# Two attention projections as float32r products of high and low halves

### Which function is being tuned?

```python
# layer 0: Wq 512x512, Wk and Wv 512x128; layer 1: wq, wk, wv 512x512; 32 query heads of 16
x = x + _layernorm(_L0_attn_ref(_layernorm(x), Wq, Wk, Wv, Wo))
x = x + _layernorm(_L0_ffn_ref(_layernorm(x), W, b, A, Bm, Wr))
x = x + _layernorm(_L1_attn_ref(_layernorm(x), wq, wk, wv, wo))
x = x + _layernorm(_L1_ffn_ref(...))
# inside an attention
q, k, v = x @ Wq, x @ Wk, x @ Wv          # the projection
q, k = rope(q), rope(k)
out = softmax(causal(q @ k.T / 4)) @ v @ Wo
```

### What was edited?

Both projections make their Q and K blocks, and layer 1 also its V tiles, as three float32r products each (high by high, high by low, low by high) in place of one float32 product. ScalarE makes the high halves of each weight block, of the columns and of the rotated parts; VectorE makes the low halves by subtraction. Weight halves are made anew for each block in a ring of three; columns have one buffer, and the transposes of the next chunk are issued around the last block of a chunk. Row statistics are made chunk by chunk. Layer 1's weights get their place and their load in the LoRA stage, layer 1's attention has one stack loaded early instead of three, GpSimd sets the other stacks' ones at the start of attention, and the loops of projection, output and LoRA stages are unrolled.

```diff
--- before.py
+++ after.py
...
@@ project @@
+    wide = VN == CH
+        rows = [sb(f"rows{t}", [P, HID]) for t in range(TPC)]
+        xh, xl = sb("x_high", [P, KT, CH], F32R), sb("x_low", [P, KT, CH], F32R)
+        if wide:
+            vh, vl = sb("v_high", [P, KT, CH], F32R), sb("v_low", [P, KT, CH], F32R)
+        else:
+            xT = sb("xT", [P, KT, CH])
+        wh = [sb(f"w_high{i}", [P, KT, P], F32R) for i in range(PART_RING)]
+        wl = [sb(f"w_low{i}", [P, KT, P], F32R) for i in range(PART_RING)]
...
-                load_weights(k, sp, 1, next_w, FRONT, next_w["front_loaded"])
-                load_weights(k, sp, 1, next_w, next_w["late"], next_w["late_loaded"])
...
@@ project, GpSimd: the row statistics of chunks 2 and 3 come behind n = 1 and 3 @@
@@ project, ScalarE @@
+            def weight_high(n):
+
+                if n >= PART_RING:
+                    act.wait_ge(proj_ready, n - PART_RING + 1)
+                nc.scalar.activation(wh[n % PART_RING][:, :, :], weight(n % QK), ACT.Copy).then_inc(wh_ready, 1)
+
+            def part_high(n):
+
+                i = n % PART_RING
+                act.wait_ge(rotated, n + 1)
+                if n >= PART_RING:
+                    act.wait_ge(parts_sent[i], sent(n))
+                nc.scalar.activation(parts[i][:, 0, :], straight[i][:, :], ACT.Copy).then_inc(high_ready, 1)
+
+            def normalize(c, t):
+
+                n = c * TPC + t
+                if c > 0:
+                    act.wait_ge(turned, n - TPC + 1)
+                nc.scalar.activation(rows[t][:, :], k.x[:, n, :], ACT.Identity, bias=s["shift"][:, n:n + 1],
+                                     scale=s["rstd"][:, n:n + 1]).then_inc(made, 1)
...
+            def high_columns(c, t):
+
+                n = c * TPC + t
+                act.wait_ge(turned, n + 1)
+                if c > 0:
+                    act.wait_ge(proj_ready, c * QK)
+                    act.wait_ge(v_ready, n - TPC + 1)
+                at = slice(t * P, (t + 1) * P)
+                bank = turn_bank[t % 2][:, :].rearrange("p (a n) -> p a n", a=KT)
+                if not wide:
+                    nc.scalar.activation(xT[:, :, at], bank, ACT.Copy).then_inc(columns_copied, 1)
+                nc.scalar.activation(xh[:, :, at], bank, ACT.Copy).then_inc(high_copied, 1)
...
+            act.wait_ge(w["front_loaded"], 16 * len(FRONT))
+            weight_high(0)
             act.wait_ge(s["rows_ready"], 1)
             for t in range(TPC):
-                act_normalize(k, act, r, s, 0, t)
-
-            def chunk(c, last):
-
-                if not first(c):
-                    act.wait_ge(v_ready, c * TPC)
-                for t in range(TPC):
-                    act_columns(k, act, r, c, t)
-                if first(c):
-                    act.wait_ge(s["rows_ready"], 2)
-                if not last:
+                normalize(0, t)
+            for t in range(2):
+                high_columns(0, t)
+            weight_high(1)
+            for t in range(2, TPC):
+                high_columns(0, t)
+            weight_high(2)
+            if wide:
+                for kt in range(0, KT, 2):
+                    nc.scalar.activation(vh[:, kt:kt + 2, :], w["v"][:, kt:kt + 2, :], ACT.Copy).then_inc(vh_ready, 1)
+            act.wait_ge(ones_ready, 1)
...
+                if n + PART_RING < N:
+                    weight_high(n + PART_RING)
+                if n > 0:
+                    part_high(n - 1)
+                for t in range(TPC - 1):
+                    if VALUES_BEHIND[t] == m - 1:
+                        copy_values(c, t)
+                if m == 0 and c > 0:
+                    copy_values(c - 1, TPC - 1)
+                if c + 1 < NCH and m < TPC:
+                    if m == 0:
+                        act.wait_ge(s["rows_ready"], c + 2)
+                    normalize(c + 1, m)
+                if c + 1 < NCH and m == QK - 1:
                     for t in range(TPC):
-                        act_normalize(k, act, r, s, c + 1, t)
-                if first(c):
-                    act.wait_ge(ones_ready, 1)
-                for t in range(TPC):
-                    act.wait_ge(v_ready, c * TPC + t + 1)
-
-                    b, half = c // HALVES, c % HALVES
-                    at = units[:, :, bass.ds((half * TPC + t) * GV * VW, GV * VW)]
-                    dst = at.rearrange("p u (g e) -> p u g e", g=GV)[:, bass.ds(b * NG, NG), :, 0:HD]
-                    src = v_bank[t % 2][:, 0:VN].rearrange("p (u g e) -> p u g e", u=NG, g=GV)
-                    nc.scalar.activation(dst, src, ACT.Copy).then_inc(v_copied, 1)
-
-            chunk(0, False)
-            act.wait_ge(s["rows_ready"], NCH)
-            with act.Fori(1, NCH - 1) as c:
-                chunk(c, False)
-            chunk(NCH - 1, True)
+                        high_columns(c + 1, t)
...
@@ project, TensorE @@
+            def turn(c, t):
+
+                n = c * TPC + t
+                pe.wait_ge(made, n + 1)
+                if n >= 2:
+                    pe.wait_ge(low_made if wide else high_copied, n - 1)
+                for kt in range(KT):
+                    mm = nc.tensor.transpose(turn_bank[t % 2][:, kt * P:(kt + 1) * P], rows[t][:, kt * P:(kt + 1) * P], k.ident[:, :])
+                mm.then_inc(turned, 1)
+
+            def values(c, t):
...
+                        for i, (column, value) in enumerate(((xh, vh), (xh, vl), (xl, vh))):
+                            mm = nc.tensor.matmul(v_bank[t % 2][:, :], column[:, kt, t * P:(t + 1) * P], value[:, kt, :],
+                                                  start=(kt == 0 and i == 0), stop=(kt == KT - 1 and i == 2))
+                else:
...
-                    for kt in range(KT):
-                        mm = nc.tensor.matmul(bank[:, :], wt[:, kt, col * P:(col + 1) * P], r["xT"][:, kt, :],
-                                              start=(kt == 0), stop=(kt == KT - 1))
+            for n in range(N):
+                c, m = divmod(n, QK)
+                pe.wait_ge(wl_ready, n + 1)
+                if m == 0:
+                    pe.wait_ge(low_made, (c + 1) * TPC)
+                if n >= PART_RING:
+                    pe.wait_ge(proj_used, n - PART_RING + 1)
                 for kt in range(KT):
+                    for i, (weight_, column) in enumerate(((wh, xh), (wh, xl), (wl, xh))):
+                        mm = nc.tensor.matmul(qk_bank[n % PART_RING][:, :], weight_[n % PART_RING][:, kt, :], column[:, kt, :],
+                                              start=(kt == 0 and i == 0), stop=(kt == KT - 1 and i == 2))
+                mm.then_inc(proj_ready, 1)
+                for t in range(TPC - 1):
+                    if VALUES_BEHIND[t] == m:
+                        values(c, t)
+                if c + 1 < NCH and m == QK - 2:
+                    turn(c + 1, 0)
+                    turn(c + 1, 1)
+                if m == QK - 1:
+                    values(c, TPC - 1)
+                    if c + 1 < NCH:
+                        turn(c + 1, 2)
+                        turn(c + 1, 3)
...
@@ project, VectorE @@
-                    nc.vector.tensor_copy(part[:, 0, :], straight[i][:, :]).then_inc(chain, 1)
...
+            def weight_low(n):
+
+                dve.wait_ge(wh_ready, n + 1)
+                nc.vector.tensor_tensor(wl[n % PART_RING][:, :, :], weight(n % QK), wh[n % PART_RING][:, :, :].bitcast(F32),
+                                        ALU.subtract).then_inc(wl_ready, 1)
+
+            def part_low(n):
+
+                i = n % PART_RING
+                dve.wait_ge(high_ready, n + 1)
+                nc.vector.tensor_tensor(parts[i][:, 1, :], straight[i][:, :], parts[i][:, 0, :].bitcast(F32), ALU.subtract
+                                        ).then_inc(parts_ready, 1)
+
+            def low_columns(c, t):
+
+                at = slice(t * P, (t + 1) * P)
+                full = turn_bank[t % 2][:, :].rearrange("p (a n) -> p a n", a=KT) if wide else xT[:, :, at]
+                if not wide:
+                    dve.wait_ge(columns_copied, c * TPC + t + 1)
+                dve.wait_ge(high_copied, c * TPC + t + 1)
+                nc.vector.tensor_tensor(xl[:, :, at], full, xh[:, :, at].bitcast(F32), ALU.subtract).then_inc(low_made, 1)
+
+            loaded = k.x_loaded if layer == 0 else None
+            dve_row_statistics(k, dve, s, loaded, (0,))
+            weight_low(0)
+            for t in range(2):
+                low_columns(0, t)
+            weight_low(1)
+            for t in range(2, TPC):
+                low_columns(0, t)
+            weight_low(2)
+            if wide:
+                for i, kt in enumerate(range(0, KT, 2)):
+                    dve.wait_ge(vh_ready, i + 1)
+                    nc.vector.tensor_tensor(vl[:, kt:kt + 2, :], w["v"][:, kt:kt + 2, :], vh[:, kt:kt + 2, :].bitcast(F32),
+                                            ALU.subtract).then_inc(vl_ready, 1)
```

(177 more changed lines are left out.)

92 lines of the change are left out of this document (19 added, 73 removed).

### What did one profiled run look like?

How to read it: one execution, slowest core, us unless ns; L and a number is a source line. 1 busy time by engine, 2 the same in 40 slices (tenths; PEclk the granted TensorE clock), 3 DMA queues, 4 the chain that set the end, 5 groups by cost and what they waited for, 6 DMA issues and landing times. The chain is left out here.

```text
span 1953.7 us, 31136 instructions
## 1 busy us (share of the span) xinstructions
PE 1723.3 (88%) x11648; PEld 962.9 (49%) x11648; DVE 1301.4 (67%) x2152; ACT 902.3 (46%) x1154; POOL 478.6 (24%) x851
## 2 busy tenths in 40 slices
PE   6978888888888899799988888888878589999998
PEld 3544444444434355344444444444434268888886
DVE  5588888888862645455588888888837966545454
ACT  3105666666675433211026666666673243434332
POOL 4312122122121311442311222222225553100000
PEclk9978999999999999899969999999998889999999
DMA  8441223313300000125604355355205232000000
GB/s 315 132 113 28 46 35 51 52 29 51 52 4 1 0 1 1 55 104 129 175 2 59 46 67 65 48 60 68 36 2 170 76 69 55 22 1 22 1 22 22
DMA packets 57875, 111.78 MB, mean 57 GB/s; under 512 B 19687, under 2 KB 20727, under 8 KB 57224
## 3 DMA queue, kind: packets, MB, share of 16 engines
q1 hardware_dynamic: 54104, 98.81, 24.9%
q0 software_dynamic: 2048, 9.51, 1.6%
q10 hardware_dynamic: 1584, 1.57, 0.2%
HBM read 77.36 MB, written 32.51 MB: 56 GB/s over the span
## 5 line engine op out<-in xcount | busy, mean ns | idle before, releaser
L820 ACT ACTIVATE att_probs<-banks 128x1024 f32<-128x1024 f32 x576 | 567.7, 1025 | 371.5 <-PE banks L725 371.5
L862 DVE TENSOR_REDUCE att_chunk_max<-banks 128x2 f32<-128x1024 f32 (+2 forms) x640 | 626.5, 1008 | 124.7 <-PE banks L715 74.4
L705 PE MATMUL banks<-att_k_stack,att_q_stack 48*128 48x512 f32 (+3 forms) x1536 | 318.6, 425 | 103.0 <-ACT att_probs L820 84.4
L662 POOL TENSOR_SCALAR_AFFINE_SELECT att_probs<-att_probs 128x256 f32<-128x256 f32 x512 | 199.8, 408 | 732.5 <-ACT att_probs L820 723.3
L747 PE MATMUL banks<-att_probs,att_v_unit 128*17 128x512 f32 (+3 forms) x3072 | 305.2, 492 | 7.5 <-ACT att_probs L820 3.4
L725 PE MATMUL banks<-att_q_stack,att_k_stack 50*128 50x512 f32 (+3 forms) x1536 | 279.0, 405 | 16.4 <-DVE att_chunk_max L862 13.1
L725 PEld LDWEIGHTS banks<-att_q_stack,att_k_stack 50*128 50x128 f32 x1536 | 129.5, 186 | 234.1 <-issue 102.2
L705 PEld LDWEIGHTS banks<-att_k_stack,att_q_stack 48*128 48x128 f32 x1536 | 153.9, 197 | 180.5 <-ACT att_probs L820 144.6
L439 PE MATMUL banks<-proj_xT,w_front 128*128 128x512 f32 x416 | 187.4, 604 | 5.8 <-ACT proj_xT L234 5.8
L1522 PE MATMUL banks<-ffn_x_high,ffn_w_high 128*128 128x512 f32 (+1 forms) x352 | 139.1, 395 | 2.6 <-DVE ffn_x_low L1582 1.5
L1522 PE MATMUL banks<-ffn_x_low,ffn_w_high 128*128 128x512 f32 (+1 forms) x352 | 137.9, 392 | 0.0
(11 more groups left out here) (145 smaller groups left out, 2281.8 us busy)
## 6 DMA issues: line engine op xcount, KB each, us to landing
att_q_stack<-q_parts SPq DMA_DIRECT2D x192, 128.0 KB, 4.9
q_parts<-proj_parts SPq DMA_DIRECT2D x32, 512.0 KB, 3.3
att_k_stack<-k_parts SPq DMA_DIRECT2D x96, 128.0 KB, 6.3
k_parts<-proj_parts SPq DMA_DIRECT2D x20, 512.0 KB, 2.8
att_k_stack<-k_parts SPq DMA_DIRECT2D x96, 64.0 KB, 4.5
gate_up_room<-in_qweight_gu SPq DMA_DIRECT2D x8, 688.0 KB, 5.5
x<-in_x SPq DMA_DIRECT2D x4, 1024.0 KB, 11.1
out<-x SPq DMA_DIRECT2D x16, 256.0 KB, 2.1
```

Of the source, the lines that this page charges most:

```text
L662: pool.affine_select(out=block, in_=block, compare_op=ALU.is_ge, fill=0.0, base=0, pattern=[[0, 2], [1, P]], channel_multiplier=-1).then_i ...
L705: mm = nc.tensor.matmul(banks[:, e, at:at + b - a], q_stack[slot][rows, p, qt * P:(qt + 1) * P], k_stack[slot][rows, p % KP, a:b], start=T ...
L820: nc.scalar.activation(probs[(c * NS + s) % PROB_SETS][p][:, :, :], ring[(begin + pos) % RING][:, :, :], ACT.Exp, scale=1 / HD ** 0.5).the ...
L862: r = nc.vector.reduce_max(tile[:, 2 * p:2 * p + 2, to:to + 1], banks[:, :, at:at + b - a], AX.X)
```

### How long did it take before?

| | before |
|---|---|
| median of 3 runs (lowest to highest) | 1956.5 us (1953.22 to 1958.85) |
| the profiled execution, its span | 1955.44 us, 1953.7 us |
| mean granted TensorE clock | 0.957 |
| busy: TensorE, VectorE, ScalarE, GpSimd | 1723.3, 1301.4, 902.3, 478.6 us |
| projection of layer 0, first to last Q/K/V product | 19.4 to about 113 us |
| projection of layer 1, first transpose to last product | 794.4 to about 978 us |

### Did it help?

The kernel now needs 0.6% less time.

| | before | changed |
|---|---|---|
| median (lowest to highest), 5 runs | 1956.5 us (1953.22 to 1958.85) | 1944.0 us (1942.54 to 1946.21) |
| ratio, 95% interval | | 0.994 (0.9925 to 0.9954) |
| the profiled execution, its span | 1955.44, 1953.7 us | 1946.09, 1944.4 us |
| mean granted TensorE clock | 0.957 | 0.943 |
| busy: TensorE, VectorE, ScalarE | 1723.3, 1301.4, 902.3 us | 1689.9, 1337.9, 970.6 us |

The kernel is 0.6% faster, 12.5 us by the medians. These are five runs of each kernel, two more than the table of before counts; its median and range stay as they were. The milestones are starts of instructions in the traces.

The account below looks back on a forecast made before the run. The prediction took TensorE to bound both projections before the change, and VectorE to bound layer 0's after it. Its sum was 1956.5 - 32 (layer 1) + 8 (layer 0) = 1932.5 us, said as 1934, 8 in 10 between 1918 and 1949.

Parts of the forecast that it names:

- A block falls from 3.43 to 2.74 us on TensorE, and TensorE bounds layer 1: Both projections: each block gets 0.7 us cheaper on TensorE, 48 blocks in layer 1 and 20 in layer 0.
- A chunk of layer 1 takes 36.7 us, the stage 152 us, 32 us less than before: Layer 1's projection: 11 blocks of 2.74 us plus 6.6 us per chunk, four chunks about 147 us, against 184 us before.
- The start, forecast as 5 us: Layer 1's projection: 5 us of start, added to about 147 us for the four chunks.
- VectorE bounds layer 0, and the stage is 8 us longer: Layer 0's projection: VectorE's 3.5 us blocks make a 23 us chunk; later row statistics and longer start give 8 us more.
- The stops: Chunk ends, columns single-buffered: TensorE waits for VectorE's last block and four low tiles, about 6.5 us after that block's product.
- Loops taken out of the other stages: 2 us less: Stages other than the projections: taking out their loops saves 2 us.
- extra barriers: Barriers added by the change cost 2 us more, against the 2 us less from loops.
- Two missing stacks load under the maxima of the first unit: Layer 1's attention: the first unit spends some 20 us on its maxima, under which the two missing stacks load.
- The way to the slower side, VectorE bounding layer 1 too: Layer 1's projection: VectorE over 4.5 us a block through waits, layer 0 losing 25 us: 1975 us; slower given 0.04.

### Why was the prediction right in its range, and where its terms missed?

The forecast was 1934 us, between 1918 and 1949, with 0.92 on faster. The measured 1944.0 us lies in the range, but the gain is 12.5 us where 22.5 were forecast. The range held partly by luck: the unrolled loops gave 9 us where 2 had been put down, and without these 7 us the kernel would have taken about 1951 us (an estimate by subtraction), outside the range.

**Main cause.** Most of the 12.5 us comes from the unrolled loops of the output and LoRA stages, and the two projections nearly cancel. Unrolled alone, the kernel before went from 1956.2 to 1945.7 us, by the ratio 9 us. The float32r products of layer 1's projection are the largest single gain: with one float32 product per block there the kernel took 1973.5 us, 29.5 us more than the changed one. Layer 0's projection in the same form gives much of that back: with it alone as before, the kernel took 1931.4 us, 12.6 us less than the changed one. By medians the steps are 10.5 us for the unrolling (1956.2 - 1945.7), 14.3 us for layer 1's new projection with all that it brings along (1945.7 - 1931.4, both unrolled and with layer 0 as before), and 12.6 us lost in layer 0 (1944.0 - 1931.4). They add up to 12.2 us by their making, each starting where the last one ends, so the sum is no check of its own. The projections together are worth only 1.7 us by this count, and 3.5 us if the unrolling is put at 9.

**A block falls from 3.43 to 2.74 us on TensorE, and TensorE bounds layer 1.** Right. Products start 0.23 us apart at the full clock, 12 of them to a block. One float32 product per block made the stage 194.9 us long, against 161.4 to 166.6 us in three traces with three float32r products: 0.59 to 0.70 us for each of 48 blocks. The time grew by 29.5 us, 0.61 us a block.

**A chunk of layer 1 takes 36.7 us, the stage 152 us, 32 us less than before.** The chunk was right (37.7 us), the stage was not. It took 161.4 us from first transpose to attention, 22.9 us less than before, and 164.3 us when run again. The step that failed is the end of the stage, taken as the last product plus nothing. Before, the last V tiles came behind the last K block and hid its round through VectorE, GpSimd and the store; TensorE stood still for 0.9 us. Now it stands still for 7.0 us. Moving the V tiles as tried didn't bring it back: with all four behind the last block the kernel took 1946.5 us. VectorE, at 3.4 us a block, took up the last one 4 us earlier in its chunk, and the third V tile then waited 4.8 us for a bank, because its copies out came late. An order without that wait was not tried. The start, forecast as 5 us, took 6.9. The time between them, forecast as 147 us, took 147.5 us.

**VectorE bounds layer 0, and the stage is 8 us longer.** The direction was right and the size too small: 14.0 us in the profile, 12.6 us in the time. A chunk was forecast as 23 us and a little more, as long as before. It took 29.4, 26.3 and 26.8 us from its first product to the next chunk's, where it had taken 25.6, 24.4 and 24.1 us. Between the stops TensorE was as full as VectorE: 2.7 us a block and 0.9 us a narrow V tile are 3.6 us, and VectorE's block is 3.5. What the forecast lacked is the clock. At each chunk's end TensorE has only transposes, while ScalarE and VectorE make the next columns in the one buffer, and the granted clock falls to 0.50. The next block then takes 4.8, 5.3 and 5.3 us at the three stops instead of 2.7, together 7.3 us more. The stops themselves lasted 9.7, 5.9 and 5.9 us, where about 6.5 us were forecast; ahead of the long one VectorE had made row statistics from 40.8 to 43.8 us. The first product came at 24.6 us and not at 19.4. The forecast had also not counted the idle time ahead of layer 0's attention, which rose from 5.3 to 9.0 us.

**Loops taken out of the other stages: 2 us less.** Mis-sized by 7 us. It measured 9 us, and 7.2 us of it lie in the LoRA stage (84.9 us from the first mixed product to the last, not 92.1), where TensorE's waits for the mixed rows fell from 5.5 to 0.7 us. The waits of 5.5 us stand in the trace of before and could have been read there; whether the loop itself made ScalarE late there, or only the order it forces, isn't shown. The 2 us put down for extra barriers are shown by no run: the idle time ahead of layer 1's first transposes is 8.45 us, against 8.01 before.

**Two missing stacks load under the maxima of the first unit.** Right. Attention in layer 1 now has one stack loaded early instead of three. It took 450.9 us before, and 451.0 us in two variants with the same attention (one float32 product per block in layer 1; the last V tiles behind the last block). The changed kernel itself showed 455.9 us in its first profile and 452.5 us when run again, with a half clock of 58.0 and 47.8 us. So the 5 us of the first profile are for the most part the clock of that execution. The gap of 7 us ahead of attention may add to the half clock, but 24 idle products that closed it left the time at 1944.5 us against 1944.6.

**The way to the slower side, VectorE bounding layer 1 too.** It didn't happen, and it was near: 3.4 us a block on VectorE against 4.1 us on TensorE with the V tiles between (12 pieces of 2.74 us to 8 blocks).

### What carries over to other kernels?

Price a product and the halves that feed it on each engine, and stage by stage: the same rewrite paid where wide V tiles gave TensorE 12 blocks a chunk, and lost where it had five blocks and narrow tiles. Of the versions run, the one with layer 0's projection left as before was the fastest, at 1931.4 us. Whoever makes a buffer single must look at the stop it causes and also at the clock behind it, since the first block behind each of three stops paid 2.1 to 2.6 us more; a second column buffer in layer 0 was not tried. And in a sum of small terms, test the unrolled loops by themselves: here they were worth 9 of 12.5 us.

### What did the runs show of the hardware that was not expected?

- Each of layer 0's three stops (9.7, 5.9 and 5.9 us, in which TensorE did only eight transposes) was followed by products 0.43 us apart for the next 4 to 5 us, then 0.23 us apart. The clock record shows 10.2, 6.8 and 6.8 us at 0.50.
- The half clock at the start of the same attention lasted 58.0 us in one execution and 47.8 us in another of the same kernel, and the stage took 455.9 and 452.5 us. The Trainium skill ("TensorE: Matmul & The Clock Gate", Part 1) calls the number of slow products at a kernel's start run-variable; at the start of this stage the two traces show such a difference as well.
- GpSimd's addition of 128x512 float32 took a median of 1.65 us before and 1.29 us in the changed kernel (52 of each), with nothing changed in it. What differs is what VectorE did beside it. Before, in 50 of the 52 a VectorE subtraction of two SBUF tiles ran beside the first half microsecond, and these took 1.58 to 1.66 us; the two without it took 1.26 and 1.27 us. In the changed kernel only three additions ran wholly beside subtractions of two SBUF tiles (the low columns of layer 0), and took 1.58 to 1.65 us; the other 49 took 1.26 to 1.30 us, also those that met such a subtraction for 0.3 us or less, and those beside subtractions of layer 1's low columns, which read one input from PSUM. That the two engines get in each other's way is argued from this pattern; no run moved the one instruction alone. Two lines of before:

```profile
956.08 0.68 DVE L499 TENSOR_TENSOR proj_parts<-proj_straight,proj_parts 128x512 fp32r<-128x512 f32 x1
956.24 1.65 POOL L378 TENSOR_TENSOR proj_straight<-proj_straight,proj_swapped 128x512 f32<-128x512 f32 x1 [1.78 <-DVE proj_swapped L481]
```
